# Negated scores copied to SBUF by VectorE, exponentials made there in place, and products in pairs, in the second attention of a fused block

**Profiler page.** The page is one execution under the profiler, slowest core; times in us unless marked ns, Lnnn a source line. Parts: engine busy times, 40 slices in busy tenths (PEclk is TensorE's granted clock), DMA queues, the critical chain, the costliest instruction groups (busy, mean ns, idle before and its releaser), DMA issues. The chain is left out here.

```text
span 2752.2 us, 38754 instructions
## 1 busy us (share of the span) xinstructions
PE 2375.9 (86%) x12438; PEld 1036.6 (38%) x12672; DVE 2516.9 (91%) x2602; ACT 2550.5 (93%) x4763; POOL 1277.4 (46%) x1891
## 2 busy tenths in 40 slices
PE   5788888877787787777788999999999999999998
PEld 2244444443443343344342333333333333333334
DVE  4899999999999999999988999999999999999995
ACT  4899999999999999999988999999999999999994
POOL 0146666654455555455442244444434434444444
PEclk8799999999999999999999999999999999999999
DMA  7521212233311111111111111111111101111100
GB/s 211 122 63 50 73 52 69 60 87 82 73 29 35 43 31 34 43 39 33 42 37 50 34 46 43 35 40 44 38 36 45 45 28 47 43 32 43 43 30 16
DMA packets 190929, 140.77 MB, mean 51 GB/s; under 512 B 92163, under 2 KB 177669, under 8 KB 190726
## 3 DMA queue, kind: packets, MB, share of 16 engines
q1 hardware_dynamic: 190406, 137.69, 18.2%
q10 hardware_dynamic: 320, 0.59, 0.1%
HBM read 92.04 MB, written 41.94 MB: 49 GB/s over the span
## 5 line engine op out<-in xcount | busy, mean ns | idle before, releaser
L1050 DVE TENSOR_REDUCE nmax<-score 128x1 f32<-128x1024 f32 x1024 | 1197.7, 1213 | 104.1 <-PE score L815 96.6
L1023 DVE TENSOR_REDUCE nmax<-score 128x1 f32<-128x1024 f32 x1024 | 1210.9, 1218 | 74.3 <-PE score L753 64.6
L1258 ACT ACTIVATE big<-score,nmax 128x1024 f32<-128x1024 f32 x1024 | 1138.3, 1120 | 67.4 <-DVE nmax L1023 56.7
L1301 ACT ACTIVATE score<-score,nmax 128x1024 f32<-128x1024 f32 x1024 | 1119.4, 1099 | 45.9 <-DVE nmax L1050 44.4
L815 PE MATMUL score<-big,shared 128*128 128x512 bf16 x1956 | 627.2, 402 | 264.1 <-ACT score L1301 226.0
L753 PE MATMUL score<-shared 128*128 128x512 bf16 x1906 | 575.1, 385 | 65.5 <-ACT big L1258 32.6
L734 PE MATMUL bank_g<-big,qw 128*32 128x512 f32 x4096 | 544.4, 605 | 1.0 <-ACT qcol L1286 1.0
L753 PEld LDWEIGHTS score<-shared 128*128 128x128 bf16 x2048 | 138.2, 97 | 593.5 <-ACT big L1258 536.3
L815 PEld LDWEIGHTS score<-big,shared 128*128 128x128 bf16 x2048 | 131.0, 98 | 563.8 <-ACT score L1301 470.4
L709 PEld LDWEIGHTS bank_f<-norms,w_fc_sb 128*128 128x128 f32 x2048 | 278.5, 192 | 75.7 <-ACT hid L1219 37.0
L709 PE MATMUL bank_f<-norms,w_fc_sb 128*128 128x128 f32 x2048 | 297.3, 278 | 10.7 <-ACT hid L1219 9.7
(11 more groups left out here) (146 smaller groups left out, 1665.8 us busy)
## 6 DMA issues: line engine op xcount, KB each, us to landing
shared<-q_parts SPq DMA_DIRECT2D x256, 64.0 KB, 2.4
shared<-kb_parts SPq DMA_DIRECT2D x256, 64.0 KB, 2.2
shared<-vb_parts SPq DMA_DIRECT2D x256, 64.0 KB, 2.2
big<-k_parts SPq DMA_DIRECT2D x48, 192.0 KB, 5.3
big<-k_parts SPq DMA_DIRECT2D x24, 256.0 KB, 7.9
kb_parts<-pieces SPq DMA_DIRECT2D x96, 64.0 KB, 1.6
vb_parts<-pieces SPq DMA_DIRECT2D x96, 64.0 KB, 1.6
shared<-in_x SPq DMA_DIRECT2D x32, 128.0 KB, 2.3
```

The costliest lines, as they stand in the source:

```text
L1023: v.tensor_reduce(nmax[:, par, c // NCH, c % NCH:c % NCH + 1], score_b(turn, c)[:, :], AX.X, ALU.max, negate=True).then_inc(max_b, 1)
L1050: v.tensor_reduce(nmax[:, par, c // NCH, c % NCH:c % NCH + 1], score_a(turn, c)[:, :], AX.X, ALU.max, negate=True).then_inc(max_a, 1)
L1258: a.activation(expo[:, c // NCH, (c % NCH) * CH:(c % NCH + 1) * CH], score_b(turn, c)[:, :], ACT.Exp, bias=nmax[:, par, c // NCH, c % NCH: ...
L1301: a.activation(s[:, :], s[:, :], ACT.Exp, bias=nmax[:, par, c // NCH, c % NCH:c % NCH + 1], accum_out=esum[:, par, c // NCH, c % NCH:c % N ...
```

**Old kernel.**

| What | Value |
|---|---|
| Time, median of 3 runs | 2753.06 us (2750.82 to 2753.78) |
| The profiled execution's own time | 2754.12 us |
| Its span in the trace | 2752.2 us |
| TensorE matmul busy | 2375.9 us (86%) |
| VectorE busy | 2516.9 us (91%) |
| ScalarE busy | 2550.5 us (93%) |
| GpSimd busy | 1277.4 us (46%) |
| Mean granted TensorE clock | 0.975 |

**Reference program.**

```python
def _L0_attn_b_ref(x, Wq, bq, Wk, bk, Wv, bv, temperature):
    B, T, D, H = (4, 256, 256, 16)
    b, t, d = x.shape                      # 2, 2048, 256
    h = temperature.shape[0]
    dh = d // h
    q = (x @ Wq + bq).reshape(b, h, dh, t)
    k = (x @ Wk + bk).reshape(b, h, dh, t)
    v = (x @ Wv + bv).reshape(b, h, dh, t)
    attn = jnp.einsum('bhdt,bhds->bhts', k, v) * temperature
    attn = jax.nn.softmax(attn, axis=-1)
    out = jnp.einsum('bhdt,bhts->bhds', q, attn)
    return out.reshape(b, t, d)
```

**Modification.** VectorE no longer only reduces a slot: one `tensor_scalar` multiplies the scores by -1, writes them to the slot's place in `expo`, and takes the minimum of the negated scores into `nmax` (the second operation, a minimum with the largest float, is also the one that reduces). ScalarE makes the exponentials there in place, with scale -1. TensorE's scores now wait for VectorE instead of ScalarE to give a PSUM buffer free, and the waits for the products of the tile before move from ScalarE to VectorE, one for each quarter of a tile. The products of each half come two to a slot.

```diff
-PROD_AT = [6, 7, 9, 10, 12, 13, 15, 16], [22, 23, 25, 26, 28, 29, 31, 32]
+PROD_AT = [7, 7, 10, 10, 13, 13, 16, 16], [22, 22, 25, 25, 28, 28, 31, 31]
+INF = float(np.finfo(np.float32).max)
...
+        def row_chunk(c):
+            return expo[:, c // NCH, (c % NCH) * CH:(c % NCH + 1) * CH]
...
# TensorE, scores
-                need(pe, exp_b, CPT * i + c - NBUF + 1)
+                need(pe, max_b, CPT * i + c - NBUF + 1)
...
# TensorE, order of the products
-                    if i1 is not None and c + CPT in PROD_AT[1] and not (isinstance(i1, int) and i1 == 0):
-                        product(i1, 0, PROD_AT[1].index(c + CPT))
-                    if i1 is not None and c in PROD_AT[0]:
-                        product(i1, 1, PROD_AT[0].index(c))
+                    for n, at_c in enumerate(PROD_AT[0]):
+                        if i1 is not None and c == at_c:
+                            product(i1, 1, n)
...
# VectorE
+                if c % (CPT // 4) == 0:
+                    need(dve, prod_done, H * (i - 1) + (c // (CPT // 4) + 1) * (H // 4))
                 dve.wait_ge(scores_b, CPT * i + c + 1)
-                v.tensor_reduce(nmax[:, par, c // NCH, c % NCH:c % NCH + 1], score_b(turn, c)[:, :],
-                                AX.X, ALU.max, negate=True).then_inc(max_b, 1)
+                v.tensor_scalar(row_chunk(c), score_b(turn, c)[:, :], -1.0, INF, ALU.mult, ALU.min,
+                                accum_out=nmax[:, par, c // NCH, c % NCH:c % NCH + 1]).then_inc(max_b, 1)
...
# ScalarE
-                    need(act, prod_done, H * (i - 1) + HALF)
-                if c == CPT // 2:
-                    need(act, prod_done, H * i)
                 act.wait_ge(max_b, CPT * i + c + 1)
-                a.activation(expo[:, c // NCH, (c % NCH) * CH:(c % NCH + 1) * CH], score_b(turn, c)[:, :],
-                             ACT.Exp, bias=nmax[:, par, c // NCH, c % NCH:c % NCH + 1],
+                a.activation(row_chunk(c), row_chunk(c), ACT.Exp, bias=nmax[:, par, c // NCH, c % NCH:c % NCH + 1], scale=-1.0,
                              accum_out=esum[:, par, c // NCH, c % NCH:c % NCH + 1]).then_inc(exp_b, 1)
```

**Effect.** The kernel now needs 0.87% less time.

The kernel after takes 2730.27 us (median of 4 runs, 2727.77 to 2734.15) against 2753.34 us before: a ratio of 0.9913 (95% interval 0.99 to 0.9927), 23 us faster.

What follows compares the result with a forecast made beforehand. VectorE was taken as the only limit: 38.6 us of work plus 2.6 of readouts plus 0.2 of waits made 41.4 per tile, +0.9; times 32 tiles +28 us, about 2780 us, range 2710 to 2815.

Steps and rivals of the forecast that it cites:

- the rival: Second attention: the minimum comes with the copy at no extra instruction; tile about 39.2 us, kernel about 2712; faster 0.33.
- the sum: Second attention, VectorE: 38.6 + 2.6 = 41.2 us, with 0.2 of waits 41.4 per tile; about 2780 us.
- a price in VectorE's waits: Second attention: early release and pairing act only on waits, VectorE's being 4.65% of the tile, 1.9 us.
- 32 x 0.08 = 2.6 us per tile, all on what becomes the only limit: VectorE, second attention: a second instruction fetches each slot's minimum, costing 0.08 us, 2.6 us per tile of 32 slots.
- 0.2 of remaining waits: VectorE, second attention: waits left per tile after the change, 0.2 us, taking 41.2 to 41.4 us.
- the pairs' 1.8: TensorE, second attention: two products in a row take 1.92 us, one 1.07; eight pairs save about 1.8 us per tile.
- The length of the copy: VectorE, second attention: copy with its minimum lasts about as long as the reduction, 1.22 us, both streaming 1024 elements from PSUM.

**Why the prediction was wrong.**

The forecast was 2780 us (2710 to 2815), slower with a chance of 0.60; the kernel came out at 2730.27 us, faster by 0.9%, on the other side. That it still lies inside the range is owed to the width of the range, whose lower end lies by the rival's 2712 us and not by the sum.

**The main cause of the gain: TensorE no longer waits for ScalarE to give a score buffer back.** With the new kernel complete but for that one wait, which was set back to the exponentials, it took 2819.81 us in place of 2730.27. These 90 us hold also what the pairs of products cost while the late release is in force; with the copy and the early release and no pairs, the kernel is still 17 us faster than before, and the copy, 1217 ns against the reduction's 1219, is not what made it so. Before, TensorE could write a score buffer again only after VectorE and ScalarE had both been through it; in 1000 us VectorE was idle 46.2 us before its reductions, mostly for scores, and ScalarE 44.1 us before its exponentials, mostly for maxima. The forecast had this mechanism right, and gave it a price in VectorE's waits (1.9 us of a tile of 40.5).

**The step that failed: "32 x 0.08 = 2.6 us per tile, all on what becomes the only limit".** The forecast charged VectorE 0.08 us per slot for fetching the minimum of the copy, and took VectorE to be the engine that sets the time. The readout of the minimum does exist as a second instruction of 83 ns, one for each slot. The Trainium skill says that too ("VectorE: DVE Perf Modes", Two Vector instructions with no wait between them: an operation that writes out its accumulator is two instructions), and the trace agrees with 804 readouts for 805 copies. But the price of the readout in the sum is nil, not 0.08 us: where VectorE does not wait, the next copy starts at the same time as the readout, and copies follow one another at 1.14 us, as the reductions did. The price had been taken from another small operation on VectorE, behind which the next started 0.08 us later, and the existence of the readout from ScalarE, which fetches its row sums by a second instruction. VectorE did not become the limit either. In the terms of the forecast, 38.6 us of work, 2.6 of readouts and 0.2 of remaining waits made 41.4 us per tile; measured were 38.0 of work with the readouts in it and 1.7 of waits, 39.75 together (956.75 busy and 43.25 idle us for 805 slots). So the waits left on VectorE were mis-sized too.

**The rival of the forecast had the right side, and in part by luck the right neighbourhood.** It said that the minimum comes out at no extra instruction, that all three engines are then full, and that the tile falls to about 39.2 us and the kernel to 2712. There is an extra instruction, only without a price; and of the three engines only ScalarE came near to full (98.1%, with TensorE at 93.7% and VectorE at 95.7%). The 39.2 was not worked out: the rows of before give 38.8 us per tile for ScalarE, 38.6 for VectorE and, with the pairs' 1.8 taken off, 37.4 for TensorE. The tile fell to 39.75: 39.0 of ScalarE's work and 0.74 of its waits (18.55 us in 1000). Most of those waits, 15.5 us, came about once in a tile and right behind a wait of VectorE: at the layer norm's statistics VectorE waited for the attention's output, whose way goes through ScalarE, a DMA and GpSimd, for 14.0 us in 1000, against 3.3 before. With the statistics three slots later, and nothing else changed, the kernel took 2710.63 us and the tile 39.1. The difference of 32 x (39.75 - 39.12) = 20 us is the 19.6 us measured. So this wait is shown to be the rest; why it grew was not tested. It is long in the two kernels with the early release and the statistics in their old place (14.0 and 16.4 us) and short in the three without the early release (0.3 to 3.3).

**The length of the copy was right:** 1217 ns, where about 1.22 us was taken from the reduction's 1219.

**The pairs were about right in size and incomplete in effect.** They were said to save about 1.8 us per tile on TensorE, and its products fell from 17.0 to 15.4 us per tile. But in the old kernel with its late release the pairs alone made it 45 us slower (2800.3 against 2754.89): in its trace VectorE and ScalarE each stand about 0.9 us for the scores that come behind a pair of 1.92 us. With the copy and the early release but without pairs the kernel took 2738.23 us, 17 us faster than before, so most of the gain needs no pairs; how much they add there stays open within the intervals (0.9913 to 0.9951 without them, 0.99 to 0.9927 with them).

**ScalarE's longer exponential got no term in the sum.** From SBUF it lasts 1143 ns against 1120 from PSUM, and ScalarE's work grew from 38.7 to 39.0 us per tile, while TensorE's fell from 39.0 to 37.2 and VectorE's was 38.0; that left ScalarE the fullest engine. The Trainium skill's figures ("VectorE: DVE Perf Modes", The TRN2 errata — SBUF-src ops pay a fixed extra latency per instruction, 224 cycles against 172 at 1.2 GHz) would give an estimate of 43 ns more; the trace shows 23.

**What to carry to other kernels.**

When three engines pass buffers around a loop and all are about 95% busy, look at which wait gives a buffer back: here copying the data out at an earlier stage gained 17 us although ScalarE's work grew, and pairing the products on TensorE without that lost 45 us. Price an added instruction by the start of the next one on that same engine, not by its length or by another operation's gap. After a loop has been opened, look for the place where an engine still waits for a slow side path, and move that place: here it gave 20 us, nearly as much again as the change itself.

**What the runs showed of the hardware that was not expected.**

VectorE's accumulator readout (83 ns, 804 times in 1000 us) starts together with the next copy and leaves its pace at 1.14 us for 1024 fp32 elements from PSUM, the pace of a plain reduction; on ScalarE the next exponential starts 0.09 us after the start of the readout (189 ns), as the exponential before it ends. The exponential in place in SBUF is 23 ns longer than from PSUM to SBUF (1143 against 1120 ns).
